# Cross-attention and expert block on one core: ScalarE copies turned exponentials ahead of its next exponential, with five smaller edits

## What was changed

ScalarE's exponential of step t + 2 moves from the head of its step t to behind the copy of step t. Beside it: the first half's value copies go from VectorE to ScalarE; ScalarE takes the second magnitudes before its first exponential and scales the projection weight itself; the inverse root has two Newton steps instead of three, the second of a higher order (7 links for 9); the first four weight roundings move from steps 8 to 11 to steps 11 to 14; four more gate operations stand ahead of the last division; the filler products ahead of the routing weights go from 3 to 1; and the scaled weights are written to PSUM (`chosen`) instead of in place.

```diff
-        WHIGH = {8: 0, 9: 1, 10: 2, 11: 3}
+        WHIGH = {11: 0, 12: 1, 13: 2, 14: 3}
...
-        AFTER_DIVIDE = {NT - 2: 3, NT - 1: 2}
-        WAIT_FOR_W2 = 3
+        AFTER_DIVIDE = {NT - 2: 3, NT - 1: 6}
+        WAIT_FOR_W2 = 1
...
+            magnitudes(1, s_eu)
             act.wait_ge(consts_set, 1)
             act.wait_ge(escale_ready, 1)
+            nc.scalar.mul(wat[:, 3], wat[:, 3], vback[:, 0:1]).then_inc(proj_scaled, 1)
             exps(0)
...
             exps(1)
-            magnitudes(1, s_eu)
+            for k in range(2):
+                act.wait_ge(vT_psum, k + 1)
+                nc.scalar.copy(values_turned_to(0, k),
+                               ps[0:SKV, (7, 6)[k], :].rearrange("p (h g e) -> p h g e", h=CHUNKS, g=GROUPS))\
+                    .then_inc(v_ready, 1)
             for t in range(NT):
-                if t + 2 < NT:
-                    exps(t + 2)
                 post(0, t - 0.5)
                 fill(t)
                 post(0, t - 0.25)
...
                 nc.scalar.copy(PT[:, t % 2].rearrange("p a n -> p (a n)").bitcast(F32),
                                ps[0:SKV, 4:6, :].rearrange("p a n -> p (a n)")).then_inc(pT_copied, 1)
+                if t + 2 < NT:
+                    exps(t + 2)
                 if t in WHIGH:
                     act.wait_ge(wfac_ready, 1)
                     weights_high(WHIGH[t])
...
-                for _ in range(3):
-                    yield from after(nc.vector.tensor_tensor(t, var, y, ALU.mult))
-                    yield from after(nc.vector.scalar_tensor_tensor(out=t, in0=t, scalar=-0.5, in1=y, op0=ALU.mult, op1=ALU.mult))
-                    yield from after(nc.vector.scalar_tensor_tensor(out=y, in0=t, scalar=1.5, in1=y, op0=ALU.add, op1=ALU.mult))
+                yield from after(nc.vector.tensor_tensor(t, var, y, ALU.mult))
+                yield from after(nc.vector.scalar_tensor_tensor(out=t, in0=t, scalar=-0.5, in1=y, op0=ALU.mult, op1=ALU.mult))
+                yield from after(nc.vector.scalar_tensor_tensor(out=y, in0=t, scalar=1.5, in1=y, op0=ALU.add, op1=ALU.mult))
+                yield from after(nc.vector.scalar_tensor_tensor(out=t, in0=var, scalar=ROOT_3_8, in1=y, op0=ALU.mult, op1=ALU.mult))
+                other = t
+                if small:
+                    other = lnt[:, 0:n]
+                    nc.vector.tensor_tensor(other, t, y, ALU.mult)
+                yield from after(nc.vector.tensor_tensor(t, t, y, ALU.mult))
+                yield from after(nc.vector.scalar_tensor_tensor(out=t, in0=t, scalar=-1.25 / ROOT_3_8, in1=other,
+                                                                op0=ALU.add, op1=ALU.mult))
+                yield from after(nc.vector.scalar_tensor_tensor(out=y, in0=t, scalar=1.875, in1=y, op0=ALU.add, op1=ALU.mult))
...
-                yield from after(nc.vector.tensor_tensor(wgt[:, :, :], wgt[:, :, :], factor, ALU.mult))
-                nc.vector.tensor_tensor(w2[:, :, 1], wgt[:, :, :], w2[:, :, 0], ALU.subtract).then_inc(w2_ready, 1)
+                yield from after(nc.vector.tensor_tensor(chosen, wgt[:, :, :], factor, ALU.mult))
+                nc.vector.tensor_tensor(w2[:, :, 1], chosen, w2[:, :, 0], ALU.subtract).then_inc(w2_ready, 1)
...
-                nc.vector.tensor_scalar(wat[:, 3], wat[:, 3], vback[:, 0:1], None, ALU.mult).then_inc(proj_scaled, 1)
-                yield
...
-            for k in range(2):
-                values_copied(0, k)
```

More of the change, by code:

```diff
@@ L40 @@
 SCALE = float(HD) ** -0.5
+ROOT_3_8 = 0.375 ** 0.5
 LN4096 = 8.317766166719343
```

## What the kernel has to compute

```python
h = layernorm(x)
q, k, v = h @ wq.T, ctx @ wk.T, ctx @ wv.T          # 16 heads of 8
s = where(causal, q @ k.T / sqrt(8), -inf)
x = x + (softmax(s) @ v) @ wproj.T
h = layernorm(x)
scores = sigmoid(h @ gate_w.T)                       # 32 experts in 4 groups
idx = top 8 of the two best groups by scores + gate_bias
w = 2.5 * scores[idx] / sum(scores[idx])
x = x + sum_e w_e * (silu(h @ gate_e.T) * (h @ up_e.T)) @ down_e.T + shared(h)
```

## Baseline

| what | value |
|---|---|
| median of 3 runs | 174.54 us |
| profiled execution, its span | 174.81 us, 173.0 us |
| busy: TensorE, VectorE, ScalarE, GpSimd | 87%, 71%, 54%, 37% |
| TensorE in the chain that ended last | 53% |
| copies PT of steps 0, 4, 8, 13 start at | 38.13, 49.11, 59.35, 70.73 us |
| value copies on VectorE (L611) | 1.28 us from 35.27 |
| magnitudes of the second weight (L496, ScalarE) | 2.00 us from 33.47 |
| table load for the Sigmoid (ScalarE) | 1.28 us from 71.76 |
| links of the inverse root on VectorE (L602 to L604) | 9, about 0.2 us apart, from 72.75 |
| rounding of two weight blocks (L435, ScalarE), one step | 0.70 us at 64.83 |
| last write of the routing weights (L727) | 0.64 us from 88.88 |

### Its profile

One profiled execution on the slowest core, in us unless ns is written; L12 is line 12 of the kernel. 1 busy time (PEld: TensorE's weight loads), 2 busy tenths in 40 slices (PEclk: granted clock), 3 DMA queues, 4 the chain that ended last, 5 costly groups with the idle time before them and its releaser, 6 DMA issues.

```text
span 173.0 us, 4334 instructions
## 1 busy us (share of the span) xinstructions
PE 150.0 (87%) x1718; PEld 112.1 (65%) x1718; DVE 123.2 (71%) x327; ACT 93.7 (54%) x153; POOL 64.5 (37%) x87
## 2 busy tenths in 40 slices
PE   0199895989997898567989999999999999999992
PEld 0178683768895778546556776676766667766671
DVE  0438899997999997828795885668995566555661
ACT  2446374778877699855955355893234322333210
POOL 8300028575777778982292445340000000000000
PEclk9999999999999999999999999999999999999999
DMA  5990041033240013000120000000000200000002
GB/s 148 299 370 7 0 123 32 0 59 96 74 138 2 4 62 65 0 0 6 61 61 4 0 0 0 0 6 2 0 0 4 61 0 0 4 0 0 0 0 61
DMA packets 5539, 7.56 MB, mean 44 GB/s; under 512 B 2992, under 2 KB 3504, under 8 KB 5264
## 3 DMA queue, kind: packets, MB, share of 16 engines
q1 hardware_dynamic: 4752, 6.22, 12.1%
q10 hardware_dynamic: 768, 1.07, 2.4%
HBM read 5.61 MB, written 1.05 MB: 39 GB/s over the span
## 4 chain that ended last, share of the span: by engine, by line
PE 53%; ACT 4%; DVE 4%; issue 1%
PE ps L1192 18%; PE ps L1165 8%; PE ps L1167 8%; PE ps L1166 8%; PE ps L1177 4%; PE ps L1043 2%; ACT PT L542 1%; PE ps L1070 1%; PE ps L1090 1%; ACT xn L445 1%; PE ps L980 1%; PE ps L1080 1%; DVE stats L586 1%; PE ps L1058 0%; DVE x L741 0%
## 5 line engine op out<-in xcount | busy, mean ns | idle before, releaser
L554 ACT ACTIVATE sg<-ps,winv 128x512 f32<-128x512 f32 x34 | 23.3, 686 | 40.7 <-PE ps L1167 40.6
L910 DVE SCALAR_TENSOR_TENSOR h<-ps,wroute,sg 128x512 f32<-128x512 f32 x32 | 23.9, 748 | 22.5 <-ACT sg L554 22.5
L1192 PEld LDWEIGHTS ps<-eds,hw 128*128 128x128 f32 x256 | 33.3, 192 | 5.6 <-DVE hw L919 1.7
L1192 PE MATMUL ps<-eds,hw 128*128 128x128 f32 x256 | 34.2, 276 | 0.2 <-DVE hw L919 0.2
L1165 PE MATMUL ps<-xh,wh 128*128 128x512 f16 x68 | 25.8, 379 | 0.0
L1166 PE MATMUL ps<-xl,wh 128*128 128x512 f16 x68 | 25.8, 379 | 0.0
L1167 PE MATMUL ps<-xh,wl 128*128 128x512 f16 x68 | 25.8, 379 | 0.0
L919 DVE TENSOR_TENSOR hw<-h,ps 128x512 f32<-128x512 f32 x32 | 21.6, 678 | 1.3 <-PE ps L1177 1.3
L415 POOL TENSOR_TENSOR Pl<-P,Ph 128x616 f16<-128x616 f32 x16 | 21.7, 1358 | 1.3
L542 ACT COPY PT<-ps 77x1024 f32<-77x1024 f32 x16 | 16.1, 1006 | 6.3 <-PE ps L1043 6.3
L400 POOL TENSOR_TENSOR egu<-egu,wfac 128x256 f32<-128x256 f32 x17 | 10.5, 616 | 18.8 <-ACT wh L435 18.3
(11 more groups left out here) (148 smaller groups left out, 244.0 us busy)
## 6 DMA issues: line engine op xcount, KB each, us to landing
egu<-eg SPq DMA_DIRECT2D x1, 1088.0 KB, 7.6
egu<-eu SPq DMA_DIRECT2D x1, 1088.0 KB, 9.6
eds<-ed SPq DMA_DIRECT2D x3, 256.0 KB, 2.5
x_sb<-x SPq DMA_DIRECT2D x4, 128.0 KB, 5.4
od<-On SPq DMA_DIRECT2D x2, 256.0 KB, 2.0
CT<-od SPq DMA_DIRECT2D x2, 256.0 KB
KZ<-KF SPq DMA_DIRECT2D x6, 77.0 KB, 2.2
sel<-csel SPq DMA_DIRECT2D x1, 384.0 KB, 5.2
```

Of the source, the lines that this page charges most:

```text
L554: nc.scalar.activation(sg[:, n % 2], ps[:, n % 2, :], ACT.Silu, scale=winv[:, 0:1]).then_inc(silu_ready, 1)
L910: return nc.vector.scalar_tensor_tensor(out=h1[:, m % (LAG + 2)], in0=ps[:, 2 + m % 2, :], scalar=back, in1=sg[:, m % 2], op0=ALU.mult, op ...
L1192: last = mm(ps[:, MISC if hf and r >= RL // 2 else 6, P * r:P * (r + 1)], h[:, P * r:P * (r + 1)], eds[:, at], start=(at == 0 and r in (0, ...
```

## Forecast, written ahead of the run

The prediction took one pair of PSUM banks, filled by TensorE and copied out by ScalarE, to pace the attention steps. Its sum, +1.1 − 1.0, came to about nothing: 174.5 us, range 172.7 to 176.2.

## On the chip

New time over old: 1.0079, so slower.

The changed kernel takes 176.09 us (median of 20 runs) against 174.50 us; the ratio is 1.0079, with a 95% interval of 1.0050 to 1.0108.

What follows compares the result with a forecast made beforehand.

Steps and rivals of the forecast that it cites:

- a loss of 1.1 us by the time the first half's rows are normalised: Attention steps up to the normalisation: normalising starts about 1.1 us later, the +1.1 of the sum.
- a gain of 1.0 us behind it: Behind the normalisation: filler products drop from three to one, 1.55 us becomes 0.52, the −1.0 of the sum.
- copies would come 2.6 us apart instead of 2.28: Late attention steps: a loop over two steps through GpSimd takes 5.2 us, or 2.6 per step.
- The cost was put at 1.6 us over the last five steps: Late attention steps: the last five lose about 0.3 us each to the two-step loop, 1.6 us.
- The early steps: First attention steps: copies nearer 2.9 us apart, so they don't feel the two-step loop.
- The earlier start: Ahead of the attention loop: value copies leave VectorE, the magnitude pass moves into idle time; start 0.5 to 0.8 us earlier.
- The shorter inverse root: Late normalisation: the row statistics come 0.4 us sooner by two fewer links.
- ScalarE, with its table load, now comes last: Step 13: an exponential (0.90) and a weight rounding (0.70) ahead of the table load eat ScalarE's 1.50 us wait.
- four more gate operations would fit in VectorE's 0.9 us gap: Ahead of VectorE's last division: four more gate operations in the 0.9 us gap help bring routing weights about 1.2 sooner.
- TensorE would be dense from there on: After the filler products and routing weights: TensorE works without gaps to the end.
- The routing weights were to be 1.2 us sooner: Gate on VectorE: four more early gate operations and the cheaper low half bring the routing weights about 1.2 us sooner.
- the filler: TensorE ahead of the routing weights: filler products from three to one, 1.55 us becomes 0.52, 1.03 us less.

## Review

### Why the prediction was wrong: two losses, of which one was not in the sum

The forecast was no change at 174.5 us, from a loss of 1.1 us by the time the first half's rows are normalised, and a gain of 1.0 us behind it. Measured were 176.09 us, inside the range but clearly slower (ratio 1.0079, interval 1.0050 to 1.0108).

The main cause is the place of the exponential in ScalarE's list. Behind the copy, and two steps ahead instead of three, it is on a loop of copy, exponential, GpSimd's cast and subtraction, turn, copy. That move alone, on the kernel before, costs 0.92% (175.77 us). Within the changed kernel, putting it back gives 173.57 us. The other loss is four gate operations more on VectorE ahead of its last attention division. With both put back and the other edits kept, the kernel takes 172.76 us, ratio 0.9901: the rest of the change gains 1.0%, and these two turn that into a loss of 0.8%.

| kernel | first copy to step 13's copy, us | first gate operation to first expert product, us | ratio to before |
|---|---|---|---|
| before | 32.60 | 5.26 | 1 |
| changed | 34.91 | 6.93 | 1.0079 |
| changed, order put back | 32.51 | 6.92 | 0.9974 |
| changed, division put back | 34.92 | 5.26 | 1.0036 |
| changed, both put back | 32.44 | 5.26 | 0.9901 |
| before, order alone | 35.03 | 5.26 | 1.0092 |
| before, division alone | 32.62 | 6.93 | 1.0038 |

The two columns of times are differences of starts in each run's timeline. The first follows the order and the second the division, whatever else is in the kernel; that the second is 6.93 us in both the changed kernel and the one with the division edit alone is a coincidence, as in the latter VectorE waited 0.24 us for TensorE at half clock ahead of that division. By the ratios, the order costs 0.92% to 1.36% (1.0092; 1.0079 / 0.9974 = 1.0105; 1.0036 / 0.9901 = 1.0136), and the division 0.4% to 0.7% (1.0038; 1.0043; 1.0074). The division edit alone is clear of noise on the kernel before; within the changed kernel the intervals with and without it overlap.

Point by point:

- That copies would come 2.6 us apart instead of 2.28 was right: the copies of steps 8 and 12 start at 58.06 and 68.48 us, 2.60 us per step, at 2.9 and 2.3 in turn, and TensorE waits 3.2 us for GpSimd's low parts where it had waited 0.3. The cost was put at 1.6 us over the last five steps; from the first copy to step 13's it is 2.31 us (34.91 − 32.60), since the loop binds from step 4 on. The early steps had been taken as nearer 2.9 us apart; that holds for the first three, but steps 4 to 8 of the kernel before were 2.56 us apart on average ((59.35 − 49.11) / 4), already under 2.6.
- The earlier start was put at 0.5 to 0.8 us. Counted from VectorE's copy of the magnitudes at 12 us, which leaves out how early the loads happened to land, the first copy comes at 24.76 us instead of 26.10 (36.45 − 11.69 and 38.13 − 12.03), 1.3 us earlier; this count differs from profile to profile (24.50 to 25.27 us in five kernels with the new start, 25.59 to 26.10 in three with the old), and by the means of the two groups it is 1.0 us. The shorter inverse root had been counted for the late normalisation only. It also stands at the head of the kernel, where VectorE runs its links between other operations and the first rows are ready 1.33 us sooner by the same count (4.08 us instead of 5.41).
- Counted so, normalising starts 0.76 us later (63.49 us against 62.73), where 1.1 was forecast. That ScalarE, with its table load, now comes last was right. That the sum of this part came out near is in part luck: the loop cost more than forecast, and the earlier start gave more.
- The step that failed is that four more gate operations would fit in VectorE's 0.9 us gap ahead of its last division and TensorE would be dense from there on; the sum had nothing for it. From the count of the groups to the replacing of the eight best, the four take 1.8 us (85.15 to 86.96). Two gate operations ahead of them also grow, from 0.17 and 0.18 us to 0.47 and 0.54. Together that is about 2.5 us against a gap of 0.87, so the first expert product starts about 1.6 us later (6.93 − 5.26 = 1.67). TensorE's third expert unit waits for this product. With five fillers instead of three ahead of the turn of the normalised rows, and TensorE's clock full behind it, the wait stood bare: 1.59 us.
- So the forecast gain of 1.0 us behind the normalisation became a loss. From that turn to TensorE's first use of the spread routing weights (L1177 before, L1188 after), at full clock in each, it is 14.29 us in the kernel before (76.46 to 90.75) and 14.85 in the changed one with five fillers (77.13 to 91.98). With the division put back it is 13.87 us (76.75 to 90.62), and so it is with both put back: even without the second loss the gain is 0.42 us and not 1.0.
- The routing weights were to be 1.2 us sooner. From the first gate operation to the end of their last write it was 10.28 us and is 9.67 us, so 0.6; with the division put back it is 9.95, and TensorE then waits 0.42 us for them. TensorE does save the filler (0.52 us on its list for two matmuls against 1.55 for six), but in the changed kernel it has lost more ahead of it.
- The fall of TensorE's clock to half, seen at the turn of the rows in the changed kernel, is not the main cause: the order alone loses 0.92%, and its profile shows full clock throughout. Compared run by run at a mean clock of 1.00, it takes 175.60 us (mean of 6) against 174.35 (mean of 7) for the kernel before. For the kernel before, runs at a mean clock of about 0.99 are not slower (173.98 us, mean of 8). What a fall costs the changed kernel in its usual runs wasn't settled, since two more fillers moved it instead of removing it; in its profiled run, with two falls, the stretch from the turn of the rows to the first use of the routing weights took 16.55 us (76.86 to 93.41) instead of 14.85.

### What to carry to other kernels

When an operation moves behind another in an engine's list, follow the ring that it closes: here copy, exponential, cast, subtraction, turn, copy, 5.2 us for two steps, which binds wherever steps had been less than half of that apart (2.28 us in the late ones). Work put into an idle gap has to be summed up against the gap, at the price that it has in its new company, and the next thing on that engine's list that another engine waits for (here the first expert product) has to be in the sum. A loss can hide a wait: in the changed kernel's profile, with TensorE at half clock just ahead, the wait for the product was not in the list of waits at all.

### What the runs showed of the hardware that was not expected

Two VectorE operations of the gate that took 0.17 and 0.18 us took 0.47 and 0.54 when GpSimd worked on the weights beside them; both end with the GpSimd operation that started before them (82.86 + 0.61 = 83.47 and 83.55 + 0.67 = 84.22; VectorE: 83.03 + 0.47 = 83.50 and 83.71 + 0.54 = 84.25). The two in the kernel before, where GpSimd idled beside them:

```profile
81.15 0.17 DVE L678 TENSOR_TENSOR th<-th 128x16 f32<-128x16 f32 x1
...
81.53 0.18 DVE L684 TENSOR_TENSOR th<-th 128x16 f32<-128x16 f32 x1
```

The timeline of the changed kernel:

```profile
82.86 0.61 POOL L401 TENSOR_TENSOR egu<-egu,wfac 128x256 f32<-128x256 f32 x1 [3.30 <-ACT wh L436]
83.55 0.67 POOL L404 TENSOR_TENSOR wl<-egu,wh 128x256 f16<-128x256 f32 x1
```

```profile
83.03 0.47 DVE L693 TENSOR_TENSOR th<-th 128x16 f32<-128x16 f32 x1
83.43 0.16 DVE L697 TENSOR_TENSOR th<-th 128x16 f32<-128x16 f32 x1
83.51 0.16 DVE L698 TENSOR_TENSOR th<-th 128x16 f32<-128x16 f32 x1
83.71 0.54 DVE L699 TENSOR_TENSOR th<-th 128x16 f32<-128x16 f32 x1
```

The Trainium skill, page "SBUF — State Buffer", section "SBUF: two separate sides", says that VectorE and GpSimd share a pair of ports as an exclusive lock, held for the whole instruction, and that a VectorE operation with two SBUF inputs wants it; these ends agree. So does the other side: the last write of the routing weights took 0.64 us with both inputs in SBUF, and 0.29 us once one of them came from PSUM, with GpSimd busy both times (0.67 us from 88.70 and 0.61 from 90.47):

```profile
88.88 0.64 DVE L727 TENSOR_TENSOR w<-wgt,w 128x128 f16<-128x128 f32 x1
```

```profile
90.65 0.29 DVE L742 TENSOR_TENSOR w<-ps,w 128x128 f16<-128x128 f32 x1
```

TensorE's clock was at half for some 3 to 4 us in the profile of every altered kernel but the one with the order alone, twice in that of the changed kernel, at places that moved with small edits: in the changed kernel right at the turn of the normalised rows, after TensorE had idled 2.08 us, and again from 84 to 87 us; with five fillers ahead of that turn under the fillers, after 1.26 us of idling and while TensorE was busy; with the exponential put back at the first expert unit. The turn and the stretches of the changed kernel (of a stretch: us, its length, the busy time and instructions of TensorE, its weight loads, VectorE, ScalarE and GpSimd; the granted clock stands ahead of the last two numbers):

```profile
76.86 1.06 PE L1091 MATMUL ps<-cf,xn 128*128 128x128 f32 x4 [2.08 <-ACT xn L446]
```

```profile
76.00:77.00 1.00, 0.14 (x1) 0.14 (x2) 0.00 (x0) 0.81 (x3) 0.91 (x2) 0.98 0.00 0
77.00:78.00 1.00, 1.00 (x7) 0.98 (x7) 0.00 (x0) 0.04 (x1) 0.92 (x2) 0.50 0.00 0
...
80.00:81.00 1.00, 1.00 (x17) 1.00 (x17) 0.00 (x0) 0.04 (x1) 0.00 (x0) 0.81 0.00 0
81.00:82.00 1.00, 0.31 (x13) 0.21 (x9) 0.73 (x4) 1.00 (x2) 0.00 (x0) 1.00 0.00 0
```

The Trainium skill, page "TensorE: Matmul & The Clock Gate", section "What's actually happening", names two states, 1.2 and 2.4 GHz. The stretches in which it held still show 0.50 and 1.00 of full, which agrees; the values between, 0.98 and 0.81, are read as stretches in which it changed. Why it fell at one place and not at another stays open.
